# Copying the sums to the output while the last expert multiplies

**Profile.** One profiled execution on the slowest core, in us unless ns is written; L12 is line 12 of the kernel. 1 busy time (PEld: TensorE's weight loads), 2 busy tenths in 40 slices (PEclk: granted clock), 3 DMA queues, 4 the chain that ended last, 5 costly groups with the idle time before them and its releaser, 6 DMA issues. The chain is left out here.

```text
span 2044.9 us, 26757 instructions
## 1 busy us (share of the span) xinstructions
PE 1869.2 (91%) x8020; PEld 1449.9 (71%) x8021; DVE 663.2 (32%) x1146; ACT 620.5 (30%) x848; POOL 735.3 (36%) x784
## 2 busy tenths in 40 slices
PE   6999999999999999999999678999899949786994
PEld 5887888888888888888888445566555647665883
DVE  8844300000000000000000254666566565243440
ACT  2310111111111111111111266566566315233430
POOL 0000077777477776000000254533444003443221
PEclk9999999999999999999999889999999859898997
DMA  5222233333422222222211486877777337788655
GB/s 198 90 93 88 89 90 90 89 94 89 95 88 93 74 70 79 91 87 87 87 51 46 173 307 203 281 250 263 245 239 244 120 134 229 191 227 224 184 124 142
DMA packets 120105, 293.27 MB, mean 143 GB/s; under 512 B 22237, under 2 KB 22964, under 8 KB 119980
## 3 DMA queue, kind: packets, MB, share of 16 engines
q1 hardware_dynamic: 73836, 166.67, 23.7%
q0 software_dynamic: 44784, 123.42, 22.2%
q10 hardware_dynamic: 1440, 2.62, 0.3%
HBM read 211.66 MB, written 85.93 MB: 146 GB/s over the span
## 5 line engine op out<-in xcount | busy, mean ns | idle before, releaser
L494 PE MATMUL ps_y<-w_hi,xT_lo 128*128 128x512 f32 x1600 | 628.9, 393 | 14.3 <-ACT y_out L321 7.6
L496 PE MATMUL ps_y<-w_hi,xT_hi 128*128 128x512 f32 x1600 | 624.1, 390 | 0.0
L495 PE MATMUL ps_y<-w_lo,xT_hi 128*128 128x512 f32 x1600 | 624.1, 390 | 0.0
L321 ACT ACTIVATE y_out<-ps_y 128x512 f32<-128x512 f32 x200 | 119.6, 598 | 925.8 <-PE ps_y L496 884.8
L494 PEld LDWEIGHTS ps_y<-w_hi,xT_lo 128*128 128x128 f32 x1600 | 301.2, 188 | 83.1 <-ACT y_out L321 10.7
L496 PEld LDWEIGHTS ps_y<-w_hi,xT_hi 128*128 128x128 f32 x1600 | 301.3, 188 | 63.4
L495 PEld LDWEIGHTS ps_y<-w_lo,xT_hi 128*128 128x128 f32 x1600 | 301.4, 188 | 61.3
L364 DVE TENSOR_TENSOR w_lo<-w_stage,w_hi 128x1024 fp32r<-128x1024 f32 x80 | 92.7, 1221 | 725.5 <-ACT w_hi L313 725.5
L709 POOL DMA_INDIRECT msg<-y_scratch,row_idx x168 | 190.0, 1131 | 227.3 <-PE ps_u L935 180.6
L259 POOL DMA_INDIRECT slot_scratch<-rec_buf,idx_buf x160 | 199.1, 1245 | 62.7 <-issue 44.8
L284 POOL DMA_INDIRECT win_buf<-winv_scratch,idx_buf x176 | 186.0, 1057 | 70.3 <-issue 51.4
(11 more groups left out here) (229 smaller groups left out, 2024.4 us busy)
## 6 DMA issues: line engine op xcount, KB each, us to landing
y_scratch<-y_out SPq DMA_DIRECT2D x190, 256.0 KB, 2.0
w_stage<-w_all SPq DMA_DIRECT2D x80, 512.0 KB, 6.1
e_stage<-w SPq DMA_DIRECT2D x64, 512.0 KB, 5.3
sum_scratch<-x SPq DMA_DIRECT2D x11, 512.0 KB, 7.2
y_root<-y_scratch SPq DMA_DIRECT2D x10, 512.0 KB, 5.7
y_gate<-y_scratch SPq DMA_DIRECT2D x10, 512.0 KB, 5.9
xn_scratch<-xn SPq DMA_DIRECT2D x10, 512.0 KB, 4.2
null<-xn_scratch POOLq DMA_DIRECT2D x10, 512.0 KB, 4.9
```

Source lines behind the costliest of these rows:

```text
L321: nc.scalar.activation(y_out[:, i, :], ps_y[:, i, :], ACT.Copy).then_inc(s_ysb, 1)
L494: nc.tensor.matmul(ps_y[:, (half * T + t) % 4, :], lo, w_hi[half][:, k, :], start=(k == 0), stop=False)
L495: nc.tensor.matmul(ps_y[:, (half * T + t) % 4, :], hi, w_lo[half][:, k, :], start=False, stop=False)
L496: i = nc.tensor.matmul(ps_y[:, (half * T + t) % 4, :], hi, w_hi[half][:, k, :], start=False, stop=(k == KT - 1))
```

**Old kernel.**

- timed runs: 2041.21, 2044.38, 2044.94 us
- profiled execution, its time by its span: 2044.9 us
- TensorE busy, granted clock: 1869.2 us (91%), 0.953
- GpSimd busy: 735.3 us (36%)
- 2015 to 2027 us: TensorE busy, DMA share: 2.96 us, 0.33
- 2027 to 2045 us: all engines busy, DMA share: 0.00 us, 0.84 at 284 GB/s

**Reference program.**

```python
def _L0_ffn_ref(x, router_w, router_b, w1, w2):          # x: 1250 x 1024, E = 8, F = 512
    probs = softmax(x @ router_w + router_b)             # 8 experts and one null expert
    top_v, top_i = top_k(probs, 2)
    gates = sum(one_hot(top_i, E + 1) * top_v[..., None], axis=-2)
    h = gelu(einsum('btd,edf->ebtf', x, w1))
    y = einsum('ebtf,efd->ebtd', h, w2)
    return einsum('bte,ebtd->btd', gates[..., :E], y) + gates[..., E:] * x
...
x = x + _L0_gnn_ref(layernorm(x), ...)
x = x + _L0_ffn_ref(layernorm(x)[None], ...)[0]
```

**Change tried.** The table gets two more entries: `split`, the first chunk of the last expert (at least 10), and `rest`, the number of chunks from there to the one before the last. SyncE now waits for the adds of the chunks below `split` alone, and starts the copy of `sum_scratch` to the output then. The chunks from `split` on go through the new `put_y`: GpSimd gathers their rows of `sum_scratch` into `null`, adds them to `y_sb` itself, waits until the copy has landed, and stores `y_sb` to the rows of the output by an indirect DMA. Each of these chunks but the last also issues a gather of token rows, one more in all than before.

```diff
@@ -1017,14 +1017,14 @@
-            chunk0 = sb(ph, "chunk0", [P, NX + 2], I32)
+            chunk0 = sb(ph, "chunk0", [P, NX + 4], I32)
...
-            tok = sb(ph, "tok", [P, NCH + 1], I32)
+            tok = sb(ph, "tok", [P, NCH + 2], I32)
             row = sb(ph, "row", [P, NCH], I32)
             row_f = sb(ph, "row_f", [P, NCH], F32)
             slot_gate = sb(ph, "slot_gate", [P, NCH], F32)
@@ -1051,12 +1051,14 @@
             ps_rt = ps(ph, "ps_rt", [P, 2, H // 2])
 
             z_cst = sem("phase3_constants")
+            sp_passed = sem("sp_wait_passed")
             z_dve, z_exp = sem("routing_chain"), sem("exp_made")
             z_row, z_pre = sem("expert_row_totals"), sem("expert_prefixes")
             z_hot, z_entry, z_tok = sem("place_onehot_made"), sem("entries_summed"), sem("slot_tables_made")
             z_col, z_rcol = sem("token_column_copied"), sem("row_column_copied")
             z_nl, z_ng, z_nm, z_na = sem("null_loaded"), sem("null_gate_copied"), sem("null_scaled"), sem("null_added")
             z_added = sem("expert_out_added")
+            z_bg, z_pa = sem("base_gathered"), sem("base_added")
             z_fin = sem("output_stored")
             z_w = [sem(f"expert_stage{i}") for i in range(4)]
             z_whi, z_wlo = sem("expert_hi_made"), sem("expert_lo_made")
@@ -1112,7 +1114,9 @@
                     load_null(0, 0)
                     pool.wait_ge(z_tok, 1)
 
-                    lead = pool.value_load(chunk0[0:1, NX + 1:NX + 2], min_val=T - 2, max_val=NCH - 2)
+                    last = pool.value_load(chunk0[0:1, NX + 1:NX + 2], min_val=T - 1, max_val=NCH - 1)
+                    split = pool.value_load(chunk0[0:1, NX + 2:NX + 3], min_val=T, max_val=NCH - 1)
+                    rest = pool.value_load(chunk0[0:1, NX + 3:NX + 4], min_val=0, max_val=NCH - 1 - T)
 
                     def gather(g):
 
@@ -1181,27 +1185,50 @@
                             g = j * 2 + b
                             next_gather(g + 3)
                             step(g, g, b)
-                    with pool.If(lead > T - 2):
-                        next_gather(T + 1)
+                    next_gather(T + 1)
                     step(T - 2, T - 2, 0)
-                    with pool.If(lead > T - 1):
+                    with pool.If(last > T - 1):
                         next_gather(T + 2)
                     step(T - 1, T - 1, 1, False, LAST)
                     pool.wait_ge(z_na, 16 * T)
 
-                    with pool.If(lead > T):
-                        with pool.Fori(T, lead) as g:
+                    def put_y(g, m, more):
+
+                        nc.gpsimd.tensor_copy(row_col[:, 0:1], row[:, ds(g, 1)]).then_inc(z_rcol, 1)
+                        pool.wait_ge(z_rcol, g + 1)
+                        pool.sem_inc(pool_passed, 1)
+                        pool.indirect_dma_start(null[:, 0, :], None, sum_dram, bass.IndirectOffsetOnAxis(row_col[:, 0:1], 0),
+                                                bounds_check=NP + P - 1).then_inc(z_bg, 16)
+                        if more:
+                            next_gather(g + 3)
+                        pool.wait_ge(z_bg, m * 16 + 16)
+                        pool.sem_inc(pool_passed, 1)
+                        pool.wait_ge(z_yc, g * 2 + 4)
+                        pool.sem_inc(pool_passed, 1)
+                        nc.gpsimd.tensor_tensor(y_sb[:, :], y_sb[:, :], null[:, 0, :], ALU.add).then_inc(z_pa, 1)
+                        pool.wait_ge(z_pa, m + 1)
+                        pool.sem_inc(pool_passed, 1)
+                        pool.wait_ge(z_fin, 16)
+                        pool.indirect_dma_start(out, bass.IndirectOffsetOnAxis(row_col[:, 0:1], 0), y_sb[:, :], None,
+                                                bounds_check=N - 1, oob_is_err=False).then_inc(z_ys, 16)
+
+                    with pool.If(split > T):
+                        with pool.Fori(T, split) as g:
                             next_gather(g + 3)
                             add_y(g)
                             added_y(g)
-                    with pool.If(lead > T - 1):
-                        add_y(lead)
-                        added_y(lead)
-                    with pool.If(lead > T - 2):
-                        add_y(lead + 1)
-                        added_y(lead + 1)
-                    pool.wait_ge(z_xg, lead * 16 + 48)
-                    pool.sem_inc(z_added, 1)
+                    with pool.If(rest > 0):
+                        with pool.Fori(0, rest) as m:
+                            g = nc.s_assert_within(split + m, T, NCH - 2)
+                            put_y(g, m, True)
+                            added_y(g)
+                    with pool.If(last > T - 1):
+                        put_y(last, rest, False)
+                        added_y(last)
+                        pool.wait_ge(z_xg, last * 16 + 48)
+                        pool.sem_inc(z_added, 1)
+                    pool.wait_ge(z_xg, 16 * (T + 2))
+                    pool.wait_ge(z_fin, 16)
 
                 @block.sync
                 def _(sp):
@@ -1220,8 +1247,10 @@
                     weights(0, True)
                     with sp.Fori(1, NX) as e:
                         weights(e)
-                    total = sp.value_load(chunk0[0:1, NX:NX + 1], min_val=NX, max_val=NCH)
-                    sp.wait_ge(z_added, total + 2)
+                    split = sp.value_load(chunk0[0:1, NX + 2:NX + 3], min_val=T, max_val=NCH)
+                    sp.wait_ge(z_added, split + 1)
+                    sp.sem_inc(sp_passed, 1)
+                    sp.wait_ge(z_na, 16 * T)
                     sp.dma_start(out, sum_dram[0:N, :]).then_inc(z_fin, 16)
                     sp.wait_ge(z_fin, 16)
 
@@ -1361,7 +1390,12 @@
                     for k in range(NX):
                         step(nc.vector.tensor_tensor(pre3[:, 2, k + 1:k + 2], pre3[:, 2, k:k + 1], pre3[:, 1, k:k + 1], ALU.add))
                     nc.vector.tensor_copy(chunk0[:, 0:NX + 1], pre3[:, 2, 0:NX + 1])
-                    nc.vector.tensor_scalar(chunk0[:, NX + 1:NX + 2], pre3[:, 2, NX:NX + 1], -2.0, None, ALU.add)
+                    nc.vector.tensor_scalar(chunk0[:, NX + 1:NX + 2], pre3[:, 2, NX:NX + 1], -1.0, None, ALU.add)
+                    nc.vector.tensor_scalar(chunk0[:, NX + 2:NX + 3], pre3[:, 2, NX - 1:NX], float(T), None, ALU.max)
+                    step(nc.vector.tensor_tensor(pre3[:, 0, NX:NX + 1], pre3[:, 2, NX:NX + 1], pre3[:, 2, NX - 1:NX], ALU.subtract))
+                    step(nc.vector.tensor_scalar(pre3[:, 0, NX + 1:NX + 2], pre3[:, 2, NX:NX + 1], -float(T), None, ALU.add))
+                    step(nc.vector.tensor_tensor(pre3[:, 0, NX:NX + 1], pre3[:, 0, NX:NX + 1], pre3[:, 0, NX + 1:NX + 2], ALU.min))
+                    nc.vector.tensor_scalar(chunk0[:, NX + 3:NX + 4], pre3[:, 0, NX:NX + 1], -1.0, 0.0, ALU.add, ALU.max)
                     step(nc.vector.scalar_tensor_tensor(pre3[:, 3, 0:NX], pre3[:, 2, 0:NX], float(P), ps_rt[:, 0, 0:NX], ALU.mult, ALU.add))
                     step(nc.vector.tensor_scalar(pre3[:, 3, 0:NX], pre3[:, 3, 0:NX], -1.0, None, ALU.add))
                     step(nc.vector.tensor_tensor(b[:, :, :], a[:, :, :], pre3[:, 3, 0:NX].unsqueeze(2).broadcast_to([P, NX, T]), ALU.add))
```

**Forecast.** The prediction took the kernel's end as bound by transfers, not TensorE: copy landing at 2025 us plus a 20.5 us serial chain gave 2045.5 us. It expected 2046 us, no measurable change, range 2041 to 2051 us.

**Outcome.** Change in run time: +0.47%.

The changed kernel took 2051.18 us in the median of seven runs (2047.52 to 2060.26) against 2044.38 us (2038.57 to 2049.06) before: slower, by a ratio of 1.0047 with a 95% interval of 1.0028 to 1.0067, which is 9.6 us (5.7 to 13.7 us); the medians alone differ by 6.8 us. It lies just outside the predicted range.

The account below looks back on a forecast made before the run.

Parts of the forecast that it names:

- the end of the sum: Kernel's end: after chunk 21's add, 0.9 us to the store's start and a 5 us store end it, at 2045.5 us.
- the gain: Copy to the output: may start when chunk 19's add has landed, about 2004 us, 22 us earlier.
- a serial chain: Behind the copy: chunk 20's store, then chunk 21's row column, gather, add and store, about 20.5 us against 17.8 us.
- The way to slower that the prediction named: Tail: copy held until 2027 us, GpSimd's add some 5 us, each store 6.4 us, ending at about 2052 us.
- The contention: During the copy: gathers of base and token rows, about 1 MB, share its DMA engines and cost up to 3.6 us.

Follow-up runs that it names:

- the first of these runs: Changed kernel with the wait for the last chunk's store moved from GpSimd to SyncE; ratio to before 1.0032 (1.0016 to 1.0047), median 2050.38 us.

**Why the prediction was wrong.**

**What made the kernel slower.** The change made GpSimd the last engine to finish, and GpSimd needs 5.6 us to close the program's block after its last instruction (its DRAIN, behind which all engines wait for each other). Before, it was done at 2026.7 us and its close of 5.4 us ran beside the 17.8 us copy to the output; after, the close runs from 2040.2 to 2045.8 us with nothing beside it. From the landing of the last transfer to the end of the program it was 0.4 us before and is 6.4 us now. Two runs show this from both sides. When in the kernel before GpSimd was only made to wait for the copy ahead of its close, so that it ended last, the kernel became slower by a ratio of 1.0025 (1.0011 to 1.0039). When in the changed kernel the last chunk's add and store were given to VectorE and SyncE, so that GpSimd could close meanwhile, the ratio to before fell from 1.0047 to 1.0007 (0.9987 to 1.0026). That run's store is a plain one, which leaves out the scatter to the chunk's own rows. From the add of chunk 19, the last that goes into the sums, to the end it took 8.2 us less, of which some 6.0 us are the close and most of the rest a faster add and a quicker issue of the store.

**The step that failed is the end of the sum.** The prediction added up the pieces to the landing of the last store and took that for the end of the program, as the landing of the copy had been before (2044.5 of 2044.9 us). From the issue of chunk 19's add, in us:

| piece | predicted | changed kernel |
|---|---|---|
| add lands, copy is issued | 6.4 | 6.6 |
| copy, with the gathers beside it | 21 | 18.2 |
| from the copy's landing to chunk 20's store | 0.5 | 5.0 |
| chunk 20's store | 5 | 3.4 |
| row column, gather, add and issue for chunk 21 | 10.0 | 9.6 |
| chunk 21's store | 5 | 2.6 |
| to the end of the program | 0 | 6.4 |
| sum | 47.9 | 51.8 |

All but the last piece come to 47.9 us predicted and 45.4 us measured. The pieces that were thought of were 2.5 us too long; the one that was not thought of took 6.4 us.

**That the gain would be nearly all spent on a serial chain was right.** The last expert had two chunks, 20 and 21, as the prediction counted. The copy did start 22.4 us earlier (6.6 us behind chunk 19's add instead of 29.0 us), and the pieces from its landing to that of the last store took 20.6 us, as forecast (20.5 us). That agreement is partly luck, for two errors hid in it. The stores were sized by a gather of 5.0 us and an accumulating store of 6.4 us; without the accumulation they took 3.4 and 2.6 us. And chunk 20's gather and add were taken to be done before the copy landed, which was short by 4.5 us. The way to slower that the prediction named (the copy held up until 2027 us, an add of 5 us, stores of 6.4 us) is not what happened: the add took 2.3 us, and the copy 18.2 us.

**The contention was read the wrong way round.** The prediction let two gathers, 1 MB in all, lengthen the copy by up to 3.6 us. The copy was only 0.4 us longer, and the gathers paid: the first, issued 1.6 us behind the copy, was back after 17.9 us instead of the usual 5.0 us, just behind the copy. The copy moves in rounds of sixteen packets of 64,000 B that take about 3 us each, and between two rounds at most sixteen of the gathers' 256 packets of 4 KB came through. With the copy on two engines and in 2 KB packets the gather was back after 7.8 us; which of the two helped, that run alone does not tell. Chunk 20's add and the issue of its store therefore stood behind the copy, 5.0 us in all.

**The two new table entries were left out of the sum.** Three more VectorE steps in a row, and two more table reads by GpSimd ahead of the first gather, cost 1.8 us in the trace. Alone, with the tail of the kernel before, they gave a ratio of 1.0005 (0.9992 to 1.0019), so whether the later stages take in some of it is not resolved.

**The sum after the fact.** From chunk 19's add to the end it was 47.2 us before and is 51.8 us after: 4.6 us in the tail and 1.8 us for the table are 6.4 us. In the run with the new table alone, whose tail is that of the kernel before, that tail took only 45.5 us, because the last chunk's result came 1.5 us sooner: its 24 last matmuls ran at a granted clock of 1.00 (2.4 GHz all the way) and took 5.7 us, while in the kernel before it was 0.81 (in part at 1.2 GHz) and they took 7.4 us. By that the tail's share is 6.3 us and the sum 8.1 us. In the changed kernel these matmuls are done before the copy lands. The medians differ by 6.8 us, and the interval of the ratio is 5.7 to 13.7 us. Whether some further microseconds come from elsewhere, such as the one further gather of token rows, these runs do not settle.

**What to carry to other kernels.**

Add up a kernel's end to its last instruction, closing instructions of the engines included, and ask which engine will end last after the change: an engine whose close was hidden can become the end of the program. Work that only GpSimd can issue is best done early enough that its close runs beside another engine's last transfer. And when a small, urgent transfer shares the engines with a large one, look at the large one's packet size in the trace before you take the bandwidth to be shared evenly.

**What the runs showed of the hardware.**

- GpSimd's DRAIN at the end of a block took 5.1 to 5.6 us in the program's three blocks (in the kernel before 5.52, 5.12 and 5.37 us), also when GpSimd had been idle for 17 us before it. Where it began while a DMA instruction of GpSimd was still running, it ended 5.6 and 6.2 us after that instruction, and in the first of these runs the transfer's own landing added nothing. The DRAIN of SyncE took 7 ns.
- A copy of 5 MB within device memory took 17.5 to 18.6 us in 64,000 B packets (DMA share near 0.87 with two gathers beside it), and 105.8 us at a share of 0.13 when its access pattern had an outer size of two. A gather of 512 KB issued just behind the former took 17.9 us instead of 5.0 us.
- GpSimd added two tiles of 128x1024 floats in 2.34 us, less than the 2.85 us of its product of one such tile with a column; VectorE took 1.22 us for the same add.
- A scattered store of a chunk of up to 512 KB took 3.4 and 2.6 us from issue to landing where the accumulating one took 6.4 us.
